# First attention stage and feed-forward stage merged into one program on a Trainium2 core

## The chip, the cores and the metric

The kernel runs on one core of a Trainium2 chip. The metric is the device time of one execution in microseconds (us), a median of several runs. Engines are named as the profile names them: PE is the matrix engine, PEld its weight load, DVE the vector engine, ACT the scalar engine, POOL is GpSimd, SP issues the transfers.

## The reference, cut to what matters

Four blocks are applied one after the other to x of shape (8, 256, 512), each with cross-attention to ctx of the same shape. All is float32.

```python
# L0: attention with 16 heads of 32, then a feed-forward block
h = layer_norm(x, ln1_w, ln1_b)
q, k, v = h @ q_w + q_b, ctx @ k_w + k_b, ctx @ v_w + v_b
x = x + softmax(q k^T / sqrt(32) + mask) v @ cproj_w + cproj_b
x = x + gelu(layer_norm(x, ln2_w, ln2_b) @ fc_w + fc_b) @ proj_w + proj_b   # 512 -> 2048 -> 512
# L1: single-head attention; L2: 32 query heads on 8 key heads, post-norm; L3: 16 heads, gated
```

The change concerns the seam between the two lines of L0 that update x.

## The kernel before, in words

`build` runs six phases in order: `setup_phase`, `attention_phase` (L0), `mlp_phase` (the feed-forward stage), `single_head_phase` (L1), `attention_phase` (L2) and `attention_phase` (L3). Each opens a block with one program for each engine, takes its own on-chip memory and semaphores from a `Buffers` object, and ends with a clear of its semaphores and a barrier of all engines (`Buffers.clear`, L66). Between phases x goes through memory in DRAM (`hid[0]` and so on). Each engine works off its own list strictly in order; the order is written out by hand, and semaphores tie the lists together.

Products are made exact enough by splitting each operand in two: ACT writes the high part (`high`, `high_weights`), DVE subtracts it from the source for the low part (`low`, `low_weights`), and PE adds up the three products of `PAIRS`.

`attention_phase` works on one batch of 256 rows in each body, as a software pipeline: body v does the front of batch v (turn x and ctx, q, k, v, and the split heads through DRAM), the back of batch v-1 (scores, softmax, times V) and the output product of batch v-2. The first two and last three bodies stand written out, the middle ones are a loop. So body 8 (NB) has a back and an output, and body 9 (NB + 1) only an output: y is transposed (`turn`, L752), ACT and DVE split it (L462, L578), and `token_product("O", t)` (L761) runs for both halves, with `add_output` (L722) in between, since both use one bank. Within a body the four head groups are steps g = 0 to 3; scores run two steps and the transposes of the softmax three steps behind. In body 8, therefore, steps 0 and 1 hold DVE's maxima (L630) and ACT's exponentials (L505), steps 0 to 2 the transposes of the softmax (L843) with the copies to PTb by ACT (L490) and DVE (L607), and each step a product with V (L813), a copy to OTs (L485) and a division (`divide`, L704 and L706). SP loads xres (L374) and stores the output of the batch before (L380) once `add_output` is done.

`mlp_phase` takes blocks of 512 rows (four tiles), `bodies` four of them. At its start SP loads x, the first of eight weight units (1 MB each, alternately a quarter of fc_w and of proj_w, into two stage buffers), three rows, and the next unit. DVE takes the statistics (`norm_stats`, L1065), POOL computes rstd (L1004), DVE subtracts and scales in place (`norm_apply`, L1075), POOL multiplies by and adds the norm's rows tile by tile (`norm_rows`, L1009 and L1011), PE turns each tile (L1128), and ACT and DVE split it (L1032, L1088). Then for each of 16 column groups j, `up` (L1144) makes 12 products, ACT applies gelu (L1050), ACT and DVE split the result (L1053, L1106), and `down` (L1158) adds 12 products to the output three groups later (LAG). The weight units are split by `high_weights` (L1028) and `low_weights` (L1084), three ahead of the loop and the rest at fixed columns of block 0 (`split_at`). Loading into a stage waits for the split of the unit before it in that stage:

```python
for j in range(1, len(wunits)):
    wait(sp, sem["w_lo"], j - 1)
    sp.dma_start(stage[j % 2], wunits[j][0]).then_inc(sem[f"w_in{j % 2}"], 16)
```

Of the kernel before, what the change touches and what calls it, by code (L numbers as in the profile page):

```python
# [9 lines left out]

# [12 lines left out]
P = 128  # L23
D = 512
KC = D // P
NB = 8
# [22 lines left out]
class Buffers:  # L49


    def __init__(self, nc, ctx, tag):
        self.nc, self.ctx, self.tag, self.sems = nc, ctx, tag, []

        ctx.callback(self.clear)

    def sb(self, name, shape, dt=F32):
        return self.ctx.enter_context(self.nc.sbuf_tensor(f"{self.tag}_{name}", shape, dt))
# [5 lines left out]
    def clear(self):  # L64
        self.nc.clear_and_free_semaphores(self.sems)
        self.nc.all_engine_barrier()  # L66


def setup_phase(nc, c, A):

    with ExitStack() as ctx:
        al = Buffers(nc, ctx, "set")
        stage = al.sb("vec_rows", [32, P])
        m8 = al.sb("m8", [NB, S], U8)
        m0, m1 = c["mask_rows"]
        any_key, guard = al.sb("any_key", [NB, 1]), al.sb("guard", [NB, 1])
# [36 lines left out]
        def _(dve):  # L113
# [17 lines left out]
            nc.vector.tensor_scalar(m1[:], m0[:], guard[:, 0:1], None, ALU.add).then_inc(m1_done, 1)  # L131


def attention_phase(nc, c, A, L):
# [25 lines left out]
    with ExitStack() as ctx:  # L160
        al = Buffers(nc, ctx, L["tag"])
        wq = al.sb("wq", [P, 2, KC, D], F32R)
        wk = al.sb("wk", [P, 2, KC, NK], F32R)
        wv = al.sb("wv", [P, 2, KC, NK], F32R)
        wo = al.sb("wo", [P, 2, KC, D], F32R)
        xin = al.sb("xin", [P, TT, D])
        cin = al.sb("cin", [P, TT, D])
        norm = al.sb("norm", [P, TT, D]) if has_ln else None
        xsrc = norm if ln_x else xin
        csrc = norm if ln_c else cin  # L170
        xT = al.sb("xT", [P, 2, KC, S], F32R)
        cT = al.sb("cT", [P, 2, KC, S], F32R)
        yT = al.sb("yT", [P, 2, KC, S], F32R)
        NE = 2 if GQA else 4
        E = al.sb("E", [P, 2, NE, S], F32R)
        EK = al.sb("EK", [P, 2, S], F32R) if GQA else None
        if GQA:
            qst = al.sb("qst", [KROWS, STEPS, HS, S], F32R)
            kst = al.sb("kst", [KROWS, STEPS, 2, S], F32R)
            V = al.sb("V", [P, TT, NK // HD, 32])  # L180
            mask_next, maskN = al.sb("mask_next", [P, TT, S]), al.sb("maskN", [P, TT, S])
        else:
            st = al.sb("st", [P, STEPS, HS, 2, S], F32R)
            V = al.sb("V", [P, TT, D])
        Pb = al.sb("Pb", [P, TT, HS, S])
        PTb = al.sb("PTb", [P, 2, TT, HS, S])
        OTs = al.sb("OTs", [P, BANK])
        y = al.sb("y", [P, TT, D])
        xres = al.sb("xres", [P, TT, D])
        xo = al.sb("xo", [P, TT, D])  # L190
        rows = {n: al.sb(f"row{i}", [P, w]) for i, (n, _, w) in enumerate(L["rows"])}
        negmax = al.sb("negmax", [P, TT, HS])
        nposmax = al.sb("nposmax", [P, TT, HS])
        sums = al.sb("sums", [P, STEPS, TT, HS])
        rcp2 = al.sb("rcp", [P, 2, 16])
        dummy = al.sb("dummy", [P, UNITS + 1])
        eps = al.sb("eps", [P, TT])
        stats = al.sb("stats", [P, TT, 6])
        mv = al.sb("mv", [P, TT, 2])
        veps = al.sb("veps", [P, TT])  # L200
        rstd = al.sb("rstd", [P, TT])
        pstats = al.sb("pstats", [P, TT, 6])
        pmv = al.sb("pmv", [P, TT, 2])
        pveps = al.sb("pveps", [P, TT])
        prstd = al.sb("prstd", [P, TT])
        gate = al.sb("gate", [P, 2])

        sem = {}
        for n in ("w_in0 w_in1 w_in2 row_in norm_in gate_in gate_done wT_mm w_hi w_lo x_in c_in xres_in mask_in out_st ek_w "
                  "pe_T act_hi dve_T pe_qk act_e dve_e pe_a dve_max act_exp pe_pt act_pt dve_pt pe_pv act_ot "  # L210
                  "dve_bs dve_mv pool_ve pool_rs dve_xn pool_g pool_b pool_res dve_rc dve_pbs dve_pmv "
                  "eps_set pool_pve pool_prs dve_pxn pool_pg pool_out ones_done dve_mask").split():
            sem[n] = al.sem(n)
        e_written = [al.sem(f"e_written{i}") for i in range(2)]
        stacked = [al.sem(f"stacked{g}") for g in range(STEPS)]
        block = ctx.enter_context(nc.Block())
# [3 lines left out]
        lead = ["c", 0, 1, "x"] if ln_x else ["x", 0, 1, "c"] if ln_c else ["x", "c", 0, 1]  # L220
        early = [r for r in L["rows"] if has_ln and r[0] in ("g", "b")]
        late = [r for r in L["rows"] if r not in early]
# [3 lines left out]
        LOOP = 2  # L226

        front, back, outp, nxt = (lambda v: v < NB), (lambda v: 1 <= v <= NB), (lambda v: v >= 2), (lambda v: v < NB - 1)

        def items(v):  # L230
            if v < 0:
                return [(k, t) for k in lead if k in ("x", "c") for t in range(TT)]
            has = {"y": outp(v), "O": outp(v), "BT": back(v), "V": front(v), "x": nxt(v), "c": nxt(v)}
            out = [k for k in T_BANK if has[k[0]]]
            return out

        def count(v, of=len):

            return sum(of(items(w)) for w in range(-1, v))

        def turned(seq):
            return sum(k in "xyc" for k, _ in seq)

        def ahead(v, u, of=len):

            return u * of(items(LOOP)) + count(LOOP, of) if v == LOOP else count(v, of)

        def item_no(v, u, key):
            return ahead(v, u) + items(v).index(key)

        def turn_no(v, u, key):
            return ahead(v, u, turned) + turned(items(v)[:items(v).index(key)])

        def before_in_bank(v, u, key):

            seq = items(v)
            i = seq.index(key)
            same = [j for j in range(i) if T_BANK[seq[j]] == T_BANK[key]]
            if same:
                return ahead(v, u) + same[-1] + 1  # L260
            prev = items(v - 1)
            same = [j for j, k in enumerate(prev) if T_BANK[k] == T_BANK[key]]
            return ahead(v, u) - (len(prev) - 1 - same[-1]) if same else ahead(v, u)

        def bodies(eng, body):

            body(0, 0, None, None, 0)
            body(1, 1, 0, None, 0)
            with eng.Fori(0, NB - 1 - LOOP) as u:
                body(LOOP, u + 2, u + 1, u, u)  # L270
            body(NB - 1, NB - 1, NB - 2, NB - 3, 0)
            body(NB, None, NB - 1, NB - 2, 0)
            body(NB + 1, None, None, NB - 1, 0)

        def back_step(vf, vb, g, lag):

            b, gg = (vf, g - lag) if g >= lag else (vb, g - lag + STEPS)
            return None if b is None else (b, gg)

        def unit(b, g, i):  # L280

            return b * (STEPS * UNITS) + (g * UNITS + i)


        wunits = [("q", A[L["wq"]], wq, D, L["qscale"]), ("k", A[L["wk"]], wk, NK, 1.0),
                  ("v", A[L["wv"]], wv, NK, 1.0), ("o", A[L["wo"]], wo, D, L["oscale"])]

        flat = PTb[:].rearrange("p i a b c -> p (i a b c)")
        stages = [Pb[:].rearrange("p a b c -> p (a b c)")[:, 0:KC * D], flat[:, 0:KC * D], flat[:, KC * D:2 * KC * D]]

        def stage_of(j, n):
            return stages[j % 3][:, 0:KC * n].rearrange("p (k n) -> p k n", k=KC)

        n_reads = 6 if GQA else 5

        @block.sync
        def _(sp):
            first = {"x": lambda: sp.dma_start(xin[:], rows_of(x_in, 0)).then_inc(sem["x_in"], 16),
                     "c": lambda: sp.dma_start(cin[:], rows_of(ctx_in, 0)).then_inc(sem["c_in"], 16)}
            for k in ("x", "c") if ln_x else ("c", "x"):  # L300

                first[k]()
            for j, (_, src, _, n, _) in enumerate(wunits):
                if j == 1:
                    for r, rsrc, w in early:
                        sp.dma_start(rows[r][:], A[rsrc].partition_broadcast(P)).then_inc(sem["norm_in"], 16)
                if j == 3:
                    for r, rsrc, w in late:
                        sp.dma_start(rows[r][:], A[rsrc].partition_broadcast(P)).then_inc(sem["row_in"], 16)
                    if L["oscale"] is None:  # L310
# [5 lines left out]
            def body(v, vf, vb, vo, u):  # L316
# [14 lines left out]
                for g in range(STEPS):  # L331
                    if not F:
                        continue
# [1200 lines left out]
```

## Time and profile before

| | us |
|---|---|
| median of 3 runs | 1938.69 (1938.04 to 1941.86) |
| the profiled execution, its time | 1939.85 |
| the profiled execution, its span | 1937.9 |
| PE busy in the span | 1737.8 (90%) |
| DVE, ACT, POOL busy | 1059.4, 959.2, 281.9 |

The span runs from the first to the last instruction of the profiled execution; the time also holds what lies around it. "Busy" counts only instructions that compute; a PE that is busy is not always at its peak. Times in the timeline are from the span's start. The granted clock of PE is a share of its full speed.

### The profile page before, as it was taken

What the parts mean: (1) busy time and instruction counts of PE and PEld (TensorE: products, weight loads), DVE (VectorE), ACT (ScalarE), POOL (GpSimd) and SP (SyncE); (2) the same over time, 40 slices, a digit from 0 to 9 for tenths busy, and PEclk for the clock granted to TensorE, in tenths of its full rate; (3) what the DMA queues carried; (4) which work ended last, traced back from release to release, by engine and by line L of the source; (5) the groups of instructions that cost most, each with busy time, mean ns of one, the idle gap of its engine ahead of it and who ended that gap; (6) DMA issues with size and microseconds to landing.
All of it is one profiled execution on the core that took longest, in us unless ns stands there. A gap on an engine that the chain in (4) does not pass through costs nothing. (4 is left out here: it accounts for less than half of the span.)

```text
span 1937.9 us, 34883 instructions
## 1 busy us (share of the span) xinstructions
PE 1737.8 (90%) x11889; PEld 1414.0 (73%) x11889; DVE 1059.4 (55%) x2932; ACT 959.2 (49%) x2488; POOL 281.9 (15%) x248
## 2 busy tenths in 40 slices
PE   4999999848999999699985899999999489999997
PEld 3777778737888888569975677777776377888885
DVE  5666666544422321124434778888786366666654
ACT  3656555625222222122324777777776156655653
POOL 3111112021312211000001001110111411111100
PEclk9999999978999999899995999999998699999999
DMA  6545555433110110313226333434332355555552
GB/s 205 160 144 163 162 166 166 131 115 130 44 66 12 53 44 1 114 38 127 97 79 173 93 95 103 111 77 97 93 89 45 132 183 159 163 167 153 163 148 82
DMA packets 129183, 220.20 MB, mean 114 GB/s; under 512 B 12397, under 2 KB 47690, under 8 KB 129098
## 3 DMA queue, kind: packets, MB, share of 16 engines
q1 hardware_dynamic: 129098, 219.09, 37.7%
q8 instruction: 51, 0.84, 0.2%
q14 instruction: 34, 0.28, 0.1%
HBM read 153.96 MB, written 65.08 MB: 113 GB/s over the span
## 5 line engine op out<-in xcount | busy, mean ns | idle before, releaser
L505 ACT ACTIVATE l_Pb<-ps,l_negmax 128x256 f32<-128x256 f32 x512 | 235.6, 473 | 204.8 <-DVE l_negmax L630 204.8
L607 DVE COPY l_PTb<-ps 128x512 f32<-128x512 f32 x256 | 176.3, 689 | 274.1 <-PE ps L843 273.8
L843 PEld LDWEIGHTS ps<-ident,l_Pb 128*128 128x128 f32 x2048 | 223.1, 142 | 104.5 <-issue 90.6
L843 PE MATMUL ps<-ident,l_Pb 128*128 128x128 f32 x2048 | 283.3, 282 | 1.3 <-ACT l_PTb L490 1.3
L502 ACT ACTIVATE l_Pb<-l_Pb,l_negmax 128x256 f32<-128x256 f32 x512 | 218.5, 497 | 94.3 <-DVE l_negmax L625 93.8
L793 PE MATMUL ps<-l_xT,l_wq 128*128 128x256 f32 x1152 | 216.3, 309 | 20.1 <-DVE l_E L682 6.1
L793 PEld LDWEIGHTS ps<-l_xT,l_wq 128*128 128x128 f32 x1152 | 166.9, 198 | 33.6 <-DVE l_E L682 12.7
L625 DVE CUSTOM_DVE_ANT_0 l_Pb<-ps,l_maskN 128x256 f32<-128x256 f32 x512 | 187.1, 420 | 1.0 <-issue 0.9
L1158 PE MATMUL ps<-mlp_w,mlp_gT 128*128 128x512 f32 x768 | 185.8, 391 | 0.0
L1144 PE MATMUL ps<-mlp_xT,mlp_w 128*128 128x512 f32 x768 | 184.5, 392 | 1.4 <-DVE mlp_xT L1088 1.4
L490 ACT ACTIVATE l_PTb<-ps 128x512 f32<-128x512 f32 x256 | 151.5, 592 | 60.2 <-PE ps L843 58.1
L630 DVE TENSOR_REDUCE l_negmax<-ps 128x2 f32<-128x512 f32 x256 | 164.2, 681 | 23.0 <-PE ps L872 23.0
L1144 PEld LDWEIGHTS ps<-mlp_xT,mlp_w 128*128 128x128 f32 x768 | 145.5, 190 | 32.2 <-DVE mlp_xT L1088 1.8
L761 PE MATMUL ps<-l_wo,l_yT 128*128 128x512 f32 x576 | 158.7, 406 | 9.2 <-DVE l_yT L578 5.0
L813 PE MATMUL ps<-l_PTb,l_V 128*32 128x256 f32 x2048 | 163.4, 393 | 3.1 <-DVE l_y L706 2.3
L1158 PEld LDWEIGHTS ps<-mlp_w,mlp_gT 128*128 128x128 f32 x768 | 143.3, 188 | 29.3
L1106 DVE TENSOR_TENSOR mlp_gT<-mlp_gf,mlp_gT 128x512 fp32r<-128x512 f32 x64 | 50.8, 799 | 206.7 <-ACT mlp_gT L1053 206.7
L1050 ACT ACTIVATE mlp_gf<-ps,cols 128x512 f32<-128x512 f32 x64 | 44.1, 689 | 220.9 <-PE ps L1144 220.9
L761 PE MATMUL ps<-l_wv,l_cT 128*128 128x512 f32 (+1 forms) x576 | 126.3, 358 | 15.2 <-DVE l_V L666 5.5
L793 PE MATMUL ps<-l_cT,l_wk 128*128 128x256 f32 x864 | 132.8, 290 | 0.0
L761 PEld LDWEIGHTS ps<-l_wo,l_yT 128*128 128x128 f32 x576 | 104.2, 196 | 27.1 <-DVE l_yT L578 5.6
L793 PEld LDWEIGHTS ps<-l_cT,l_wk 128*128 128x128 f32 x864 | 121.5, 199 | 3.3
(167 smaller groups left out, 2408.8 us busy)
## 6 DMA issues: line engine op xcount, KB each, us to landing
split<-l_E SPq DMA_DIRECT2D x64, 512.0 KB, 2.6
l_st<-split SPq DMA_DIRECT2D x128, 256.0 KB
l_cin<-in_ctx SPq DMA_DIRECT2D x32, 512.0 KB, 5.1
l_st<-split SPq DMA_DIRECT2D x128, 128.0 KB
hidden<-l_xo SPq DMA_DIRECT2D x24, 512.0 KB, 3.1
l_xin<-hidden SPq DMA_DIRECT2D x24, 512.0 KB, 4.1
l_xres<-hidden SPq DMA_DIRECT2D x24, 512.0 KB, 4.7
l_qst<-split SPq DMA_DIRECT2D x96, 128.0 KB
```

The source lines that it names most:

```text
L490: nc.scalar.activation(PTb[:, sp_[1] % 2, 0, 2 * p:2 * p + 2, :], ps[:, B_PT, :].rearrange("p (h s) -> p h s", h=2), ACT.Copy).then_inc(se ...
L502: last = nc.scalar.activation(Pb[:, t, h], Pb[:, t, h], ACT.Exp, bias=negmax[:, t, h:h + 1], scale=-1.0)
L505: last = nc.scalar.activation(Pb[:, t, h], ps[:, B_A + t, (h % 2) * S:(h % 2 + 1) * S], ACT.Exp, bias=negmax[:, t, h:h + 1], accum_out=sum ...
L607: nc.vector.tensor_copy(PTb[:, sp_[1] % 2, 1, 2 * p:2 * p + 2, :], ps[:, B_PT + 1, :].rearrange("p (h s) -> p h s", h=2)).then_inc(sem["dv ...
L625: last = nc.vector.tensor_tensor_reduce(Pb[:, t, h], ps[:, B_A + t, (h % 2) * S:(h % 2 + 1) * S], maskN[:, t, :], -1.0, 3.0e38, ALU.add, A ...
L630: nc.vector.tensor_reduce(negmax[:, t, 2 * p:2 * p + 2], ps[:, B_A + t, :].rearrange("p (h s) -> p h s", h=2), AX_X, ALU.max, negate=True) ...
L761: last = nc.tensor.matmul(ps[:, T_BANK[kind, t], 0:width], aT[:, a, k, t * P:(t + 1) * P], w[:, b, k, :], start=(m == 0), stop=(m == NM - 1))
L793: last = nc.tensor.matmul(ps[:, B_QK, col0:col0 + S], w[:, a, k, n0:n0 + P], aT[:, h, k, :], start=(i == 0), stop=(i == NM - 1))
L813: last = nc.tensor.matmul(ps[32 * j:32 * j + 32, B_OT, w * S:(w + 1) * S], lhsT, PTb[:, g % 2, kt, 4 * w + j, :], start=(kt == 0), stop=(k ...
L843: last = nc.tensor.transpose(ps[:, B_PT + kt, hh * S + t * P:hh * S + (t + 1) * P], Pb[:, t, 2 * p + hh, kt * P:(kt + 1) * P], ident[:])
L1144: last = nc.tensor.matmul(ps[:, B_F + j % F_RING, :], w1[:, wa, k, j * P:(j + 1) * P], xT[:, xa, k, :], start=(a == 0 and k == 0), stop=(a ...
L1158: last = nc.tensor.matmul(ps[:, B_O + t, :], gT[:, ga, j % G_RING, t * P:(t + 1) * P], w2[:, wa, j, :], start=(a == 0 and j == 0), stop=(a ...
```

## The change

The phase functions no longer open a block. They give back a `Phase` with one function for each engine, and `run` puts the functions of one or more phases into one block, followed by one clear and one barrier. L0's attention and the feed-forward stage go into one block; the others each have their own, as before. Tiles are placed at hand-written addresses (`L0_AT`, `MLP_AT`), so that the feed-forward stage's first tiles lie where the attention's front tiles were: its first weight quarters on wq and wk, its stages on wv, its x on xin and cin, its xT on norm, xT and cT. w1, w2 and gT become separate tiles for each quarter or ring place. Semaphores that a kind of attention doesn't use are no longer taken.

The attention stage then calls parts of the next stage at fixed points (`ph.then`):

- SP: at the end of body 7 it loads x of block 0, weight unit 0, the rows and unit 1 (`sync_head` part 0); at the end of body 8 units 2 and 3 (part 1). The rest of the units follow behind the last store.
- POOL: in body 8 behind the addition to xres, the whole norm of block 0 (`gpsimd_head`).
- ACT: in body 8 after step 1 and step 2, `high_weights` 0 and 1; after the last step, the high parts of the four x tiles.
- DVE: in body 8 after step 0 the statistics, after step 1 `norm_apply` and `low_weights(0)`, after step 2 `low_weights(1)`, at the end the low parts of x.
- PE: at the end of body 8 the transposes of the four x tiles (`tensor_head`), each to a bank of its own; in body 9 `up` for column groups 0 and 1 after steps 0 and 1 (`tensor_fill`), so one ahead of each output product.

The diff, cut to its core and without changes of indentation alone:

```diff
 class Buffers:
-    def clear(self):
-        self.nc.clear_and_free_semaphores(self.sems)
-        self.nc.all_engine_barrier()
...
 # attention_phase, sync
+            if ph.then and v in (NB - 1, NB):
+                ph.then.sync_head(sp, v - (NB - 1))
...
+        if not ph.then:
             sp.wait_ge(sem["out_st"], 16 * NB)
 # attention_phase, gpsimd, in body behind the xres additions
+            if ph.then and v == NB:
+                ph.then.gpsimd_head(pool)
 # attention_phase, scalar and vector, at the end of each step g
+                if ph.then and v == NB:
+                    ph.then.scalar_head(act, g)
...
+                if ph.then and v == NB:
+                    ph.then.vector_head(dve, g)
 # attention_phase, scalar and vector, at the end of the body
+            if ph.then and v == NB:
+                ph.then.scalar_head(act, STEPS)
...
+            if ph.then and v == NB:
+                ph.then.vector_head(dve, STEPS)
 # attention_phase, tensor, at the end of each step g, and at the end of the body
+                if ph.then and v == NB + 1 and g < 2:
+                    ph.then.tensor_fill(pe, g)
...
+            if ph.then and v == NB:
+                ph.then.tensor_head(pe)
 # mlp_phase
-        w1 = al.sb("w1", [P, 2, KC, NJ * P], F32R)
-        w2 = al.sb("w2", [P, 2, NJ, D], F32R)
+    w1 = [al.sb(f"w1_{i}", [P, 2, KC, D], F32R) for i in range(4)]
+    w2 = [al.sb(f"w2_{i}", [P, 2, KC, D], F32R) for i in range(4)]
...
+    def load_weights(sp, j):
+
+        wait(sp, sem["w_lo"], j - 1)
+        sp.dma_start(stage[j % 2], wunits[j][0]).then_inc(sem[f"w_in{j % 2}"], 16)
+
+    def sync_head(sp, part):
+
+        if part == 0:
+            sp.wait_ge(prev.sem["pe_T"], prev.last_front)
+            sp.wait_ge(prev.sem["out_st"], 32)
             sp.dma_start(xin[:], rows4(x_in, 0)).then_inc(sem["x_in"], 16)
+            load_weights(sp, 0)
             for n, src in (("g", "L0_xattn_ln2_w"), ("b", "L0_xattn_ln2_b"), ("ob", "L0_xattn_proj_b")):
                 sp.dma_start(rows[n][:], A[src].partition_broadcast(P)).then_inc(sem["row_in"], 16)
+            load_weights(sp, 1)
+        else:
+            load_weights(sp, 2)
+            load_weights(sp, 3)
+
+    def sync(sp):
+        for j in range(4, len(wunits)):
+            load_weights(sp, j)
+        sp.wait_ge(prev.sem["out_st"], 16 * NB)
             sp.wait_ge(sem["w_lo"], len(wunits))
...
+    def gpsimd_head(pool):
+        nc.gpsimd.memset(eps[:], 1e-5).then_inc(sem["eps_set"], 1)
+        pool.wait_ge(sem["eps_set"], 1)
+        norm_rows(pool, 0)
...
+    def bank_of(n, t):
+
+        return B_F + t if isinstance(n, int) and n == 0 else B_T
+
+    def high_weights(act, j):
                 act.wait_ge(sem[f"w_in{j % 2}"], 16 * (j // 2 + 1))
+        if j == 4:
+
+            act.wait_ge(prev.sem["dve_T"], prev.evicted)
+            act.wait_ge(prev.sem["out_st"], 16 * NB)
...
+    def scalar_head(act, g):
+
+        if g in (1, 2):
+            high_weights(act, g - 1)
+        if g == STEPS:
             for t in range(T4):
+                high(act, 0, t)
+
+    def scalar(act):
+        high_weights(act, 2)
...
+    def vector_head(dve, g):
+
+        if g == 0:
+            norm_stats(dve, 0)
+        if g == 1:
+            norm_apply(dve, 0)
+            low_weights(dve, 0)
+        if g == 2:
+            low_weights(dve, 1)
+        if g == STEPS:
             for t in range(T4):
+                low(dve, 0, t)
+
+    def vector(dve):
+        low_weights(dve, 2)
...
+    FILLS = 2
+
+    def tensor_head(pe):
+
+        pe.wait_ge(prev.sem["act_exp"], prev.units)
+        pe.wait_ge(prev.sem["act_pt"], prev.pairs)
+        pe.wait_ge(prev.sem["dve_pt"], prev.pairs)
+        for t in range(T4):
+            turn(pe, 0, t)
+
+    def tensor_fill(pe, j):
+
+        if j == 0:
+            pe.wait_ge(sem["dve_x"], T4)
+        up(pe, 0, j)
...
 # down(pe, u, j, tiles), for j == 0 of block 0
+                if isinstance(u, int) and u == 0:
+                    pe.wait_ge(prev.sem["dve_T"], prev.evicted)
...
+L0_AT = {"wq": 0, "wk": 16384, "wv": 32768, "xin": 49152, "cin": 53248, "norm": 57344, "xT": 61440, "cT": 69632, "E": 77824,
+         "row0": 86016, "row1": 88064, "row2": 90112, "st": 92160, "V": 124928, "Pb": 129024, "PTb": 137216, "wo": 153600,
+         "yT": 169984, "OTs": 178176, "y": 180224, "xres": 184320, "xo": 188416, "row3": 192512}
+MLP_AT = {"w1_0": 0, "w2_0": 16384, "stage": 32768, "xo": 40960, "xin": 49152, "xT": 57344, "row_g": 73728, "row_b": 75776,
+          "row_ob": 77824, "gT0": 79872, "gT1": 83968, "gT2": 88064, "w1_1": 92160, "w2_1": 108544, "w1_2": 124928,
+          "w2_2": 141312, "w1_3": 157696, "w2_3": 174080, "gT3": 194560, "gf": 198656}
...
-            attention_phase(nc, c, A, l0)
-            mlp_phase(nc, c, A, hid[0], hid[1])
...
+        first = attention_phase(nc, c, A, l0, places("l0", L0_AT, SMALL, SMALL + 1600))
+        mlp = mlp_phase(nc, c, A, hid[0], hid[1], places("mlp", MLP_AT, SMALL + 1600), first)
+        first.then = mlp
+        run(first, mlp)
```

## Rows read from the trace of the kernel before

**Rows 1.** The page: the span, and the granted clock in 40 slices.

```profile
span 1937.9 us, 34883 instructions
...
PEclk9999999978999999899995999999998699999999
```

**Rows 2.** Windows around the seam: start, length, busy us, clock, DMA share, GB/s.

```profile
386.00:401.00 15.00, 14.70 (x118) 10.13 (x116) 8.73 (x17) 8.79 (x32) 0.00 (x0) 1.00 0.00 1
401.00:415.00 14.00, 8.78 (x34) 6.38 (x34) 3.30 (x6) 1.24 (x3) 2.50 (x2) 0.88 0.20 75
415.00:445.00 30.00, 4.41 (x17) 2.89 (x17) 11.65 (x18) 5.11 (x6) 13.73 (x11) 0.55 0.53 184
445.00:458.00 13.00, 13.00 (x49) 10.60 (x50) 7.75 (x5) 9.85 (x11) 0.00 (x0) 0.85 0.46 163
```

**Rows 3.** Waits from 386 to 446 us: total, times, longest.

```profile
PE ps L1128 <- POOL mlp_xin L1011: 22.8, 2, 19.2
```

**Rows 4.** Timeline, the attention stage's end and the next one's first load.

```profile
401.98 0.42 DVE L706 TENSOR_TENSOR l_y<-ps,l_rcp 128x256 f32<-128x256 f32 x1
...
405.22 4.31 PE L761 MATMUL ps<-l_wo,l_yT 128*128 128x512 f32 x12 [1.66 <-DVE l_yT L578]
...
410.51 2.96 PE L761 MATMUL ps<-l_wo,l_yT 128*128 128x512 f32 x12 [0.97 <-DVE l_xo L722]
...
418.21 0.38 SPq L971 DMA_DIRECT2D mlp_xin<-hidden  x1
```

**Rows 5.** Timeline, the feed-forward stage's start up to its steady state.

```profile
424.23 2.47 DVE L1065 BATCH_NORM_STATS2 mlp_stats<-mlp_xin 128x6 f32<-128x512 f32 x4 [10.03 <-DMA mlp_xin<-hidden]
...
426.84 0.28 DVE L1070 BATCH_NORM_AGGREGATE mlp_mv<-mlp_stats 128x2 f32<-128x6 f32 x3
426.93 1.91 ACT L1028 ACTIVATE mlp_w<-mlp_stage 128x2048 fp32r<-128x2048 f32 x1 [22.69 <-DMA mlp_stage<-in_L_xattn_fc_w]
...
427.56 1.02 POOL L1004 TENSOR_TENSOR mlp_rstd<-mlp_veps,half 128x4 f32<-128x4 f32 x1
428.61 2.86 DVE L1075 TENSOR_SCALAR mlp_xin<-mlp_xin,mlp_mv,mlp_rstd 128x512 f32<-128x512 f32 x4 [1.48 <-POOL mlp_rstd L1004]
...
431.39 3.34 DVE L1084 TENSOR_TENSOR mlp_w<-mlp_stage,mlp_w 128x2048 fp32r<-128x2048 f32 x1
432.55 3.31 POOL L1009 TENSOR_TENSOR mlp_xin<-mlp_xin,mlp_row_g 128x512 f32<-128x512 f32 x1
...
441.06 1.26 POOL L1011 TENSOR_TENSOR mlp_xin<-mlp_xin,mlp_row_b 128x512 f32<-128x512 f32 x1
...
444.97 13.04 PE L1144 MATMUL ps<-mlp_xT,mlp_w 128*128 128x512 f32 x48 [1.41 <-DVE mlp_xT L1088]
...
446.02 2.29 DVE L1084 TENSOR_TENSOR mlp_w<-mlp_xo,mlp_w 128x2048 fp32r<-128x2048 f32 x1 [1.11 <-ACT mlp_w L1028]
...
457.85 2.88 PE L1158 MATMUL ps<-mlp_w,mlp_gT 128*128 128x512 f32 x12
...
460.57 2.88 PE L1144 MATMUL ps<-mlp_xT,mlp_w 128*128 128x512 f32 x12
```

**Rows 6.** Timeline, body 7's store and steps 0 to 2 of body 8.

```profile
378.04 0.50 SPq L380 DMA_DIRECT2D hidden<-l_xo  x1
...
386.74 0.43 DVE L706 TENSOR_TENSOR l_y<-ps,l_rcp 128x256 f32<-128x256 f32 x1
...
387.82 0.69 DVE L607 COPY l_PTb<-ps 128x512 f32<-128x512 f32 x1 [0.66 <-PE ps L843]
...
389.15 0.47 ACT L505 ACTIVATE l_Pb<-ps,l_negmax 128x256 f32<-128x256 f32 x1 [0.77 <-DVE l_negmax L630]
...
394.16 0.48 ACT L505 ACTIVATE l_Pb<-ps,l_negmax 128x256 f32<-128x256 f32 x1
394.27 0.42 DVE L706 TENSOR_TENSOR l_y<-ps,l_rcp 128x256 f32<-128x256 f32 x1
...
395.15 0.69 DVE L607 COPY l_PTb<-ps 128x512 f32<-128x512 f32 x1 [0.45 <-PE ps L843]
```

More of the change, by code:

```diff
@@ new lines, in attention_phase @@
+    if has_ln:
+        signals += "norm_in dve_bs dve_mv pool_ve pool_rs dve_xn pool_g pool_b "
+    if post_ln:
+        signals += "dve_pbs dve_pmv pool_pve pool_prs dve_pxn pool_pg pool_out "
+    if GQA:
+        signals += "mask_in ek_w dve_mask "
+    if W_T:
+        signals += "gate_in gate_done wT_mm "
+    for n in signals.split():
+        sem[n] = al.sem(n)
+    e_written = [al.sem(f"e_written{i}") for i in range(2)]
+    stacked = [al.sem(f"stacked{g}") for g in range(STEPS)]
+    lead = ["c", 0, 1, "x"] if ln_x else ["x", 0, 1, "c"] if ln_c else ["x", "c", 0, 1]
@@ new lines, in attention_phase, with items @@
+    early = [r for r in L["rows"] if has_ln and r[0] in ("g", "b")]
+    late = [r for r in L["rows"] if r not in early]
+    LOOP = 2
+    front, back, outp, nxt = (lambda v: v < NB), (lambda v: 1 <= v <= NB), (lambda v: v >= 2), (lambda v: v < NB - 1)
+    def items(v):
+        if v < 0:
+            return [(k, t) for k in lead if k in ("x", "c") for t in range(TT)]
+        has = {"y": outp(v), "O": outp(v), "BT": back(v), "V": front(v), "x": nxt(v), "c": nxt(v)}
+        out = [k for k in T_BANK if has[k[0]]]
+        return out
@@ new lines, in count, with turned, ahead, item_no @@
+    def count(v, of=len):
+        return sum(of(items(w)) for w in range(-1, v))
+    def turned(seq):
+        return sum(k in "xyc" for k, _ in seq)
+    def ahead(v, u, of=len):
+        return u * of(items(LOOP)) + count(LOOP, of) if v == LOOP else count(v, of)
+    def item_no(v, u, key):
+        return ahead(v, u) + items(v).index(key)
+    def turn_no(v, u, key):
+        return ahead(v, u, turned) + turned(items(v)[:items(v).index(key)])
+    def before_in_bank(v, u, key):
+        seq = items(v)
+        i = seq.index(key)
+        same = [j for j in range(i) if T_BANK[seq[j]] == T_BANK[key]]
+        if same:
+            return ahead(v, u) + same[-1] + 1
+        prev = items(v - 1)
+        same = [j for j, k in enumerate(prev) if T_BANK[k] == T_BANK[key]]
+        return ahead(v, u) - (len(prev) - 1 - same[-1]) if same else ahead(v, u)
@@ L214, in attention_phase @@
[L214 to L263, printed above, removed]
@@ L919, in mlp_phase @@
+        bodies(pe, body)
+    ph.sync, ph.gpsimd, ph.scalar, ph.vector, ph.tensor = sync, gpsimd, scalar, vector, tensor
+    ph.sem = sem
+    ph.last_front = item_no(NB - 1, 0, ("V", 1)) + 1
+    ph.evicted = count(NB + 2)
+    ph.pairs, ph.units = NB * STEPS * NPAIR, NB * STEPS * UNITS
+    return ph
+def mlp_phase(nc, c, A, x_in, x_out, al, prev):
     NJ = INNER // P
@@ new lines, in tensor, with body @@
+    def tensor(pe):
+        def body(u, N):
+            if not (isinstance(u, int) and u == 0):
+                pe.wait_ge(sem["dve_x"], u * T4 + T4)
+            for j in range(NJ):
+                if not (isinstance(u, int) and u == 0 and j < FILLS):
+                    up(pe, u, j)
+                if j >= LAG:
+                    down(pe, u, j - LAG, range(T4))
+            for i in range(LAG):
+                for half in range(2):
+                    if N and 2 * i + half < T4:
+                        turn(pe, u + 1, 2 * i + half)
+                    down(pe, u, NJ - LAG + i, range(2 * half, 2 * half + 2))
+        bodies(pe, body)
@@ L1461, in build @@
+SMALL = 206848
+def build(nc, A, out):
     with ExitStack() as ctx:
```

2075 lines of the change are left out of this document (1031 added, 1044 removed).

## The prediction

> **What bounds the kernel now.** I read the page first: the span and the granted clock along it [rows 1]. PE is busy nearly everywhere; the slice from 388 to 436 us has a clock of 7 tenths, and only two slices much later have less. The stage windows place the cause [rows 2]. From 415 to 445 us PE works 4.4 us of 30 at a granted clock of 0.55, while DVE, ACT and POOL are far from full too. That stretch is the seam between the first attention stage and the feed-forward stage. The waits name what PE stood still for: the layer norm's last pass on POOL, L1011 [rows 3]. So the seam is a chain of latencies, and the timeline gives its links.
>
> The attention drain ends with y ready at 402.40 us, the first output product from 405.22 (cold, 4.31 us) and the second until 413.47; then come the store, the barrier and SP's first load of the next stage at 418.21 [rows 4]. In the next stage x arrives 6.0 us later (424.23), the statistics are done at 427.12, rstd at 428.58, DVE subtracts from 428.61, POOL's eight passes end at 442.32, and the first of PE's up-products starts at 444.97 [rows 5]. From there PE has no gap: the first four up groups take 12.88 us up to the first down group at 457.85, and after it a group of 12 starts every 2.72 us [rows 5]. Whatever brings 457.85 forward is kept to the end, since the rest of the feed-forward stage is PE's own rate and the later stages start behind it.
>
> **The change, part by part.** *Removed:* the barrier, and with it the serial order load, norm, first product after the last store. *Added work:* none to speak of; memory is placed by hand, some semaphores go, the two weight arrays and gT become separate tiles with the same shapes per instruction. I cost these at nothing, as operands, sizes and counts stay; what they'd cost if not is rival 4.
>
> *Loads.* SP issues x, the first weight stage, three rows and the second weight stage right behind the store at 378.04 [rows 6], so x goes out at 378.6. In the seam x took 6.0 us and the weight stage behind it 8.3 us (418.64, that is behind L971's issue, to 426.93) [rows 4, 5]. Two 0.5 MB transfers are ahead of it now; 6.0 to 8.3 us gives 384.6 to 386.9, and DVE comes to it at 387.17, behind the divide [rows 6]. No stall, then; the bound above is twice 6.0 us, since as much as x's 1 MB is in flight ahead of it: 390.6, which costs 3.4.
>
> *DVE in step 0 and 1 of body NB.* The statistics take 2.89 us (424.23 to 427.12). DVE has 0.65 us idle there, so the copy at 387.82 and the maxima that ACT's exponentials wait for at 389.15 move by 2.3 us [rows 6]. ACT's exponentials end at 394.64 and the divide at 394.69 [rows 6]; the latter becomes 397.0. ACT has 0.77 us idle ahead of 389.15 [rows 6], and if each of the two pairs gives back as much, the shift is 0.8; I take 2.3, which counts none of it. The norm's own scalar step on POOL (about 1.3 us) is over long before.
>
> *The norm and the weight split in step 1.* norm_apply goes 397.0 to 399.9 (2.86), then low_weights(0), 2.29 us free or 3.34 beside POOL, until 402.2 or 403.2 [rows 5]. Its input is ACT's high_weights(0), 1.9 us behind the exponentials, from about 396.5 to 398.4, in time. Behind these two in DVE's queue stands the PTb copy of the last head group, 395.15 before [rows 6], and PE's transposes of the next pair stand behind that. So the attention's own drain is late by 7 to 8 us: copy 403, second copy 404 to 405, output addition about 405.5, divide 2 about 406.5, low_weights(1) until 409, divide 3 until 409.6 where it was 402.40. ACT's second high_weights lies in the same interval.
>
> *POOL.* In the seam it needed 13.71 us from DVE's first subtraction (428.61) to its last pass (442.32), one weight split in it [rows 5]. The same from 397.0 ends at 410.7. A pass takes 1.26 us free and took 3.31 beside that split, 2.05 more [rows 5], and the second split (406.6 to 409) now falls into the passes as well: 412.7. A rule bears on this. The Trainium skill, "SBUF — State Buffer", section "Who interferes with whom", says that a DVE instruction with two SBUF inputs and a GpSimd instruction that reads SBUF exclude each other for the whole instruction. The split is such an instruction, and the trace agrees, 3.31 against 1.26 us. By the rule the second split costs the same again, 412.7; if only the seam's one counts, 410.7 and 2 us more gained.
>
> *PE's order.* tensor_head stands in PE's queue ahead of y's transposes and both output products; it waits for all of POOL's tiles. So the last batch's output now waits for the next stage's norm: y, ready at 409.6, is turned only behind the fourth tile, at 413.8. The 3.1 us between 409.6 and 412.7 are the cover of all of DVE's insertions; past it they'd be paid. From the last pass to the first up-product it was 2.65 us (442.32 to 444.97) [rows 5], y's transposes (1.1 us) fitting in: first up at 415.4. From there PE does the four up groups, cold start included (12.88), and two output products, each 2.72 at full rate: 433.7 for the first down group. ACT's and DVE's work on y lies under up 0, the output addition of O0 under up 1, SP's stages 2 and 3 (issued about 407 and 409) land by 417. low_weights(2) stands behind the last output addition, 428.5 to 431, and up 4 (436.4) needs it. Weight unit 4 waits for it and for the final store: loaded 431 to 436, split by 438 on ACT; the product that its delay would hit next is up 6 (447), 9 us later. The stages' loads are thus no bound.
>
> *Sum.* 457.85 - 433.7 = 24.1 us. Said by parts: POOL's end moves 442.32 to 412.7, 29.6 us; minus 5.44 us of output products that now lie behind it. The clock: the products pay a cold start once in either kernel. Before, O0 took 4.31 against 2.96 for O1 [rows 4] and the first four ups 12.88 against 10.88; I keep the 2.0 in the sum and count the 1.4 of O0 as lost to the drain's new stalls (about 3 us near 401, 4 us near 409). The windows stand at 1.00 (386 to 401), 0.88, 0.55, 0.85 [rows 2], so a stall of some 3 us may cost nothing and one of 19 surely does. The Trainium skill, "TensorE: Matmul & The Clock Gate", section "What's actually happening", says the throttled state is the default and activity releases it; the trace agrees with 0.55 in the seam. By it the drain's stalls could put O0 at half rate as well, 1.4 us less gained.
>
> The profiled execution is 1939.85 us with a span of 1937.9; the span becomes 1913.8. The median of three runs, 1938.69, is 1.2 below the profiled time. The forecast for the median is 1938.69 - 24.1 = 1914.6.
>
> **The likeliest one's own range.** Best: the shift on DVE is 0.8 us and not 2.3, and no second block on POOL (2.05), 3.6 better: 1911. Worst: x late by 3.4 us, O0 cold (1.4): 1919.5.
>
> **The rivals.**
> 1. *Attention's drain becomes the bound.* DVE's additions (2.89, 2.86, two splits up to 3.34) delay y past 412.7. For it: all of them stand ahead of work that PE waits for. Against: 3.1 us of cover. With both splits at 3.34 (2.1), x 3.4 late and PE's drain work at half rate (some 4 us in its 401 to 412), y is at 419.1 and is turned by 420.2; the first down is 18.3 behind that, 438.5, or 440 with O0 cold: 1919 to 1921, and a few us beyond if the copies queue deeper. Chance 0.15.
> 2. *POOL is done sooner or the drain is hardly late*: low_weights(0) waits on ACT and lets POOL's passes through, DVE's work falls in idle time. POOL's passes free are 8 x 1.26 = 10.1 us, behind a norm_apply at 395.5 and its 1.0 us of lead: 406.6; then y decides, at about 408 with the shift of 0.8, and the first up is at 409.4 with y's 1.1 us of transposes: 6 us better, 1908.6. Chance 0.10.
> 3. *The gain is given back by the weights.* Unit 4's chain (last addition, low_weights(2), load, store landed, ACT) would have to be late by over 9 us. Five us late still costs nothing; 15 late costs 6: 1920. Chance 0.05, mostly inside the range.
> 4. *Slower: the new places and tiles slow PE's operands.* 1,536 products of the feed-forward stage at 227 ns (2.72 us over 12) [rows 5]: from 16 ns each (7%) on they eat the 24 us; at 10% 35 us, 1950. Nothing in the trace shows a reading that depends on the place. Chance 0.04.
> 5. *The change doesn't do what it says*: x lands so late or the head waits so long that the seam only shifts, gain under 4 us. PE would have to start its ups at 435, 20 us later than summed. Chance 0.02.
>
> **How the numbers follow.** The forecast's case has 0.64. Range: 1908 to 1923; below lies half of rival 2, above a part of rivals 1 and 3 and all of 4 and 5, together under 0.2. A measurement can tell about 0.2%, 3.9 us, from no change. Faster by more 0.94 (forecast, rivals 1 to 3), within 0.02 (rival 5), slower 0.04 (rival 4).
>
> **What would show it.** First up-product near 415.4, between y's transposes and O0; the first down group near 433.7; DVE without a gap in the norm's subtraction and the first weight split (L1075 and L1084 before) from 397 to 403 and the PTb copy behind it; two POOL passes of about 3.3 us; POOL's last pass ending near 412.7; a store of the last batch near 428 where it was 414; afterwards a group every 2.72 us, unchanged. Wrong it would be if the copy of x held DVE at 387, if y came after POOL's last tile, or if the groups' 2.72 us changed.

## The result: 23 us faster

| | before | after |
|---|---|---|
| median | 1938.93 us (4 runs, 1938.04 to 1941.86) | 1915.92 us (4 runs, 1911.84 to 1918.24) |
| profiled execution | 1939.85 us, span 1937.9 | 1913.98 us, span 1912.2 |
| PE busy | 1737.8 us (90%) | 1730.8 us (91%) |

The ratio is 0.9876, with a 95% interval of 0.9854 to 0.9899, so 19.6 to 28.3 us less. The forecast was 1914.6 in a range of 1908 to 1923: the time lies 1.3 us from it. The way there was not quite the one summed: POOL did not set the seam's end, and two terms were off in opposite directions.

The page after: span, PE's busy tenths and its clock, in the same 40 slices. The slice that had 7 tenths of clock in [rows 1] now has 9.

```profile
span 1912.2 us, 34859 instructions
...
PE   4999999989999999699957899999998499999997
...
PEclk9999999999999999799977999999999699999999
```

The windows of the seam after; columns as in [rows 2].

```profile
376.00:401.00 25.00, 19.16 (x138) 13.62 (x138) 20.23 (x36) 16.27 (x45) 8.92 (x9) 0.93 0.63 216
401.00:413.50 12.50, 7.88 (x54) 6.06 (x54) 9.54 (x14) 3.53 (x7) 9.41 (x7) 0.86 0.37 139
413.50:430.00 16.50, 16.46 (x73) 13.63 (x73) 7.12 (x7) 8.97 (x9) 0.31 (x1) 1.00 0.38 133
```

The 30 us of [rows 2] in which PE worked 4.4 us at 0.55 are gone. In their place stands a drain in which DVE is busy 20.2 of 25 us and 9.5 of 12.5, and a first stretch of products at full clock (413.5 to 430).

The timeline after, from body 7's store to the first down group; it answers to [rows 4 to 6].

```profile
376.26 0.47 SPq L403 DMA_DIRECT2D hidden<-l_xo  x1
376.83 0.41 SPq L1021 DMA_DIRECT2D mlp_xin<-hidden  x1
...
385.72 2.47 DVE L1128 BATCH_NORM_STATS2 mlp_stats<-mlp_xin 128x6 f32<-128x512 f32 x4 [0.34 <-DMA mlp_xin<-hidden]
...
389.82 0.47 ACT L531 ACTIVATE l_Pb<-ps,l_negmax 128x256 f32<-128x256 f32 x1 [3.22 <-DVE l_negmax L659]
...
394.65 0.42 DVE L739 TENSOR_TENSOR l_y<-ps,l_rcp 128x256 f32<-128x256 f32 x1
395.00 3.83 DVE L1138 TENSOR_SCALAR mlp_xin<-mlp_xin,mlp_mv,mlp_rstd 128x512 f32<-128x512 f32 x4
...
398.74 3.35 DVE L1144 TENSOR_TENSOR mlp_w<-mlp_stage,mlp_w 128x2048 fp32r<-128x2048 f32 x1
400.02 3.20 POOL L1061 TENSOR_TENSOR mlp_xin<-mlp_xin,mlp_row_b 128x512 f32<-128x512 f32 x1
402.02 0.68 DVE L636 COPY l_PTb<-ps 128x512 f32<-128x512 f32 x1
...
402.84 1.09 PE L875 MATMUL ps<-ident,l_Pb 128*128 128x128 f32 x4 [4.79 <-DVE l_PTb L636]
...
403.58 2.65 PE L793 MATMUL ps<-l_wo,l_yT 128*128 128x512 f32 x6
...
407.12 1.26 POOL L1061 TENSOR_TENSOR mlp_xin<-mlp_xin,mlp_row_b 128x512 f32<-128x512 f32 x1
...
407.45 3.08 DVE L1144 TENSOR_TENSOR mlp_w<-mlp_xo,mlp_w 128x2048 fp32r<-128x2048 f32 x1
...
408.05 0.41 PE L947 MATMUL ps<-ident,l_OTs 128*128 128x128 f32 x2 [0.59 <-ACT l_OTs L511]
...
408.29 1.93 PE L1197 MATMUL ps<-ident,mlp_xin 128*128 128x128 f32 x16
...
410.67 0.42 DVE L739 TENSOR_TENSOR l_y<-ps,l_rcp 128x256 f32<-128x256 f32 x1
411.01 2.47 DVE L1148 TENSOR_TENSOR mlp_xT<-ps,mlp_xT 128x512 fp32r<-128x512 f32 x4
...
413.54 3.02 PE L1210 MATMUL ps<-mlp_xT,mlp_w 128*128 128x512 f32 x12 [1.30 <-DVE mlp_xT L1148]
...
416.40 2.88 PE L793 MATMUL ps<-l_wo,l_yT 128*128 128x512 f32 x12
...
430.00 2.88 PE L1227 MATMUL ps<-mlp_w,mlp_gT 128*128 128x512 f32 x12
```

Body 7's store was issued at 378.04 before [rows 6] and at 376.26 after. Nothing had been changed ahead of it, and among the kernels run here it lies anywhere from 376.2 to 378.95. I therefore count the seam from that store. The first up-product then moves from 66.93 us behind it to 37.28, and the first down group from 79.81 to 53.74: 26.1 us from the seam. The span is 25.7 us shorter: 26.1 in the seam, 1.8 ahead of it, 2.2 lost again behind it. The median, over runs that spread by 6 us, moves by 23.0.

### The profile page after: what moved, and what is told of

It reads as the page before. It is cut to its first block and busy times, and to the rows that moved or that the text cites. A ratio compares the mean times of both kernels' runs of the same rounds, so it can differ in the third digit from the quotient of the medians.

```text
span 1912.2 us, 34859 instructions
## 1 busy us (share of the span) xinstructions
PE 1730.8 (91%) x11889; PEld 1408.3 (74%) x11889; DVE 1060.2 (55%) x2932; ACT 958.5 (50%) x2488; POOL 281.9 (15%) x248
```

## The experiments

A table first. The up-product and the down group are from the profiled execution, in us behind body 7's store; the median is over all runs. "Ratio" is against the kernel before as it ran beside each group of kernels: its medians there were 1940.50 (places_only to no_fill), 1939.64 (after_again to splits_late) and 1939.78 (the last two), while the table's first line is from the runs of the result.

| kernel | first up-product | first down group | median, us | ratio, 95% |
|---|---|---|---|---|
| before | 66.93 | 79.81 | 1938.93 | |
| places_only | 68.24 | 81.69 | 1940.51 | 0.9999 (0.9990 to 1.0009) |
| merge_only | 64.36 | 78.15 | 1938.54 | 0.9997 (0.9985 to 1.0008) |
| loads_early | 56.44 | 69.52 | 1930.63 | 0.9949 (0.9932 to 0.9965) |
| no_fill | 46.79 | 57.67 | 1919.89 | 0.9897 (0.9880 to 0.9913) |
| the changed kernel | 37.28 | 53.74 | 1915.92 | 0.9876 (0.9854 to 0.9899) |
| after_again | 37.18 | 53.63 | 1915.76 | 0.9876 (0.9859 to 0.9892) |
| pool_short | 38.13 | 54.59 | 1912.06 | 0.9869 (0.9846 to 0.9892) |
| split1_late | 36.42 | 52.87 | 1919.04 | 0.9886 (0.9867 to 0.9905) |
| splits_late | 36.09 | 52.66 | 1912.72 | 0.9858 (0.9839 to 0.9876) |
| splits_late_pool_short | 32.63 | 49.08 | 1910.33 | 0.9844 (0.9829 to 0.9859) |
| norm_body7 | 29.45 | 45.90 | 1907.01 | 0.9828 (0.9811 to 0.9846) |

In no_fill both output products stand ahead of the first up-product, so only its down group compares with the changed kernel's.

**places_only.** The new tiles and addresses, two blocks.

```diff
-        first.then = mlp
-        run(first, mlp)
+        run(first)
+        run(mlp)
 # and the heads' instructions stand in mlp_phase's own functions, in the order of before
```

> The changed kernel's tiles, addresses and separate weight tiles, but two blocks with the barrier between, and no part of the second stage inside the first. Theory (the gain is overlap alone): same as before within 0.2%, 1938.7, a group of 12 products every 2.72 us. Rival (new places slow or speed operands): off by more than 4 us, and the 2.72 us change.

The ratio is 0.9999 within 0.1%, and groups start every 2.72 us (470.46, 473.18). Rival 4 of the prediction is out: places cost nothing that the time shows.

```profile
470.46 2.88 PE L1215 MATMUL ps<-mlp_w,mlp_gT 128*128 128x512 f32 x12
473.18 2.88 PE L1200 MATMUL ps<-mlp_xT,mlp_w 128*128 128x512 f32 x12
```

The seam itself is 1.9 us longer than before (81.69 against 79.81), with no instruction moved. Of this 1.4 us arise from 8.6 to 13.1 us behind the store, where PE's granted clock is 0.62 and was 1.00 before (eight transposes of the softmax take 1.97 us and took 1.09). The windows, before and in places_only; columns as in [rows 2]:

```profile
386.64:391.14 4.50, 4.50 (x37) 3.37 (x34) 2.37 (x5) 3.73 (x16) 0.00 (x0) 1.00 0.00 0
...
386.49:390.99 4.50, 4.50 (x22) 3.85 (x18) 2.36 (x5) 2.92 (x12) 0.00 (x0) 0.62 0.00 0
```

That stretch stands at 0.62 in merge_only, no_fill, the changed kernel and after_again too, at 0.66 in norm_body7, and at 1.00 in the other five, of which pool_short, splits_late and splits_late_pool_short have 0.79 to 0.82 in the 4.9 us behind it. So a difference of up to 2 us between two seams, each from one profile, is not by itself shown to come from the edit.

**merge_only.** One block, nothing moved ahead.

```diff
-            if ph.then and v in (NB - 1, NB):
-                ph.then.sync_head(sp, v - (NB - 1))
 # all other hooks of ph.then go too; mlp_phase's functions begin with the heads
```

> One block without the barrier, but every instruction of the second stage stands behind the first stage in each engine's list. Theory: SP issues x's load right behind the last store, 3.6 us sooner than at 418.21, and the whole chain behind it moves by that: 1935.1. Rival (the barrier is most of the gain): 10 us or more. Rival (the barrier was hidden): under 1 us.

From the last store to SP's load of x it is 0.5 us where it was 4.0 before, 3.5 sooner, as expected. Against the kernel before only 1.7 us of this reached the first down group. Against places_only, which has the same tiles and the same slow stretch in its drain (last transpose at 24.65 us in both, 23.26 before), it is 3.5 us (78.15 and 81.69). The ratio doesn't tell it from no change; its interval ends at 2.9 us less, so the expected 3.6 us are missed in time. The first line is of the kernel before, the others are of merge_only:

```profile
414.23 0.38 SPq L380 DMA_DIRECT2D hidden<-l_xo  x1
...
412.56 0.38 SPq L403 DMA_DIRECT2D hidden<-l_xo  x1
413.04 0.41 SPq L1005 DMA_DIRECT2D mlp_xin<-hidden  x1
...
423.73 1.91 DVE L1130 TENSOR_SCALAR mlp_xin<-mlp_xin,mlp_mv,mlp_rstd 128x512 f32<-128x512 f32 x4 [1.48 <-POOL mlp_rstd L1040]
425.15 3.82 POOL L1045 TENSOR_TENSOR mlp_xin<-mlp_xin,mlp_row_g 128x512 f32<-128x512 f32 x1 [1.45 <-DMA mlp_row_ob<-in_L_xattn_proj_b]
425.56 2.28 DVE L1136 TENSOR_TENSOR mlp_w<-mlp_stage,mlp_w 128x2048 fp32r<-128x2048 f32 x1
...
440.60 13.96 PE L1208 MATMUL ps<-mlp_xT,mlp_w 128*128 128x512 f32 x48 [1.41 <-DVE mlp_xT L1140]
```

Two losses stand in the timeline: POOL waits for the rows and its first pass then runs into weight split 0 (3.82 us), and the four cold up groups take 13.8 us where [rows 5] has 12.9. The barrier by itself was worth 1.7 to 3.5 us of the seam, by the kernel compared with, and nothing that the time shows.

**loads_early.** As merge_only, but SP's hooks are kept.

```diff
 # attention_phase, sync: as in the changed kernel
             if ph.then and v in (NB - 1, NB):
                 ph.then.sync_head(sp, v - (NB - 1))
 # the hooks of POOL, ACT, DVE and PE go; mlp_phase's functions begin with those heads
```

> One block, and SP's loads placed as in the changed kernel; all computing of the second stage stands behind the first. Theory: the statistics start right behind the last output addition, at 414.2 and not 424.2, so 10.0 us of the gain, 1928.7; the other 13 us need the norm inside the drain. Rival (loads beside the drain delay its own transfers): under 8 us and body 8 longer.

The statistics start behind the last output addition, at 414.10, and the seam is 10.3 us shorter; the median says 9.9, against the 1940.50 beside it. Body 8 keeps its length: the drain's last transpose starts 23.2 us behind the store, 23.3 before. As expected.

```profile
413.49 0.69 DVE L745 TENSOR_TENSOR l_xo<-ps,l_xres 128x512 f32<-128x512 f32 x1 [3.19 <-PE ps L783]
414.10 2.46 DVE L1120 BATCH_NORM_STATS2 mlp_stats<-mlp_xin 128x6 f32<-128x512 f32 x4
```

**no_fill.** The changed kernel, its two up groups behind the output products.

```diff
-                if ph.then and v == NB + 1 and g < 2:
-                    ph.then.tensor_fill(pe, g)
...
-    FILLS = 2
+    FILLS = 0
```

> The changed kernel without the two up groups ahead of the output products; all 16 follow them. Theory: PE waits for y's split before the first output product (1.2 us) and for the output addition between the two (1.1 us): 2.3 us slower than the changed kernel. Rival (the fills only delay the last store, which hides nothing): the same or faster.

The seam is 3.9 us longer (57.67 against 53.74), more than the 2.3 expected. The waits came as expected: 2.58 us ahead of the first output product, where the changed kernel waits 1.30 ahead of its first up-product, and 0.97 ahead of the second, 2.3 us more in all. But the first output product also runs at about half rate behind its wait, at a granted clock of 0.63:

```profile
416.54 4.53 PE L793 MATMUL ps<-l_wo,l_yT 128*128 128x512 f32 x12 [2.58 <-DVE l_yT L607]
422.04 2.96 PE L793 MATMUL ps<-l_wo,l_yT 128*128 128x512 f32 x12 [0.97 <-DVE l_xo L755]
...
416.50:421.10 4.60, 4.53 (x12) 3.10 (x12) 0.00 (x0) 3.20 (x2) 0.00 (x0) 0.63 0.51 188
```

So the fills (the two up groups ahead of the output products) saved the waits and 1.6 us of clock on top. The last line is a window, columns as in [rows 2].

**pool_short**, with **after_again** beside it. It asks whether POOL's last pass releases PE, which was the prediction's core. The kernel leaves out POOL's four additions of the norm's bias in block 0. The expectation below calls that bias zero, but in the reference's inputs it is not; pool_short and splits_late_pool_short therefore compute something else than the reference and serve to time the chain only.

```diff
+            if isinstance(n, int) and n == 0:
+                nc.gpsimd.tensor_tensor(xin[:, t], xin[:, t], rows["g"][:], ALU.mult).then_inc(sem["pool_b"], 1)
+                continue
```

> The changed kernel unchanged, beside the next three on the same chip. 1915.9 as measured.

> POOL's four additions of the norm's bias left out for block 0 (the bias is zero), so POOL's chain is four passes of 1.27 us shorter, 5 us. Theory P (the prediction's: POOL's last pass releases PE): the first up-product comes 4 to 5 us sooner. Theory D (DVE's queue releases it: weight split 1, divide 3 and then the low parts of x): under 0.5 us.

POOL is done at 404.83, 28.0 us behind the store where it was 32.1, and the first up-product comes no sooner (38.13 against 37.28). Theory P falls: the expected 4 to 5 us are not there. The trace of the changed kernel says the same, as PE turns the x tiles at 408.29 right behind the drain's last transpose, with no wait for POOL. The intervals of the two times overlap (0.9869 and 0.9876). The test is less clean than its result: pool_short's drain ended 2.3 us later (last transpose 34.1 us behind the store, 31.8 in the changed kernel), with an output half at 2.91 us and the last products with V at 1.84 where the changed kernel has 2.65 and 1.07. From that transpose to the first up-product it was 1.4 us shorter, 4.1 against 5.5, with split 1 free of POOL's pass (2.28 us, not 3.08). So that nothing changed is a sum of two shifts.

```profile
397.26 7.57 POOL L1060 TENSOR_TENSOR mlp_xin<-mlp_xin,mlp_row_g 128x512 f32<-128x512 f32 x4 [6.26 <-DVE mlp_xin L1141]
...
403.62 0.68 DVE L636 COPY l_PTb<-ps 128x512 f32<-128x512 f32 x1
...
404.45 1.09 PE L875 MATMUL ps<-ident,l_Pb 128*128 128x128 f32 x4 [4.25 <-DVE l_PTb L636]
...
411.14 1.93 PE L1200 MATMUL ps<-ident,mlp_xin 128*128 128x128 f32 x16
```

The reader is to see that x's tiles have been ready for 6 us when PE turns them at 411.14: PE is in its own queue, behind the drain, and the drain is behind DVE's copy.

**split1_late.** Weight split 1 behind y's low part.

```diff
+                if ph.then and v == NB + 1 and g == 0:
+                    ph.then.vector_head(dve, 5)
...
-        if g == 2:
+        if g == 5:
             low_weights(dve, 1)
```

> Weight split 1 on DVE moved from behind step 2 of body 8 to behind y's low part in body 9, where DVE idled 4.7 us. Theory P: POOL's chain is as it was, no change. Theory D: divide 3 and the low parts of x come about 2 us sooner, and so does the first up-product; 1.5 to 2.5 us faster than the changed kernel.

The first up-product comes 0.9 us sooner, under the 1.5 to 2.5 of theory D and within what two profiles differ by without an edit, and the time shows nothing. What the trace does show is the end of the chain. Without the split in front, DVE works off x's low parts as fast as PE's turns and ACT's high parts supply them, and that chain from the drain's last transpose is 4.1 us (411.29 to 415.37) where it was 5.5 (408.05 to 413.54); the drain up to there took 0.5 us longer:

```profile
411.29 0.41 PE L949 MATMUL ps<-ident,l_OTs 128*128 128x128 f32 x2 [0.59 <-ACT l_OTs L511]
411.54 1.93 PE L1199 MATMUL ps<-ident,mlp_xin 128*128 128x128 f32 x16
...
415.37 3.02 PE L1212 MATMUL ps<-mlp_xT,mlp_w 128*128 128x512 f32 x12 [1.02 <-DVE mlp_xT L1150]
```

**splits_late.** Split 0 leaves step 1 as well.

```diff
         if g == 1:
             norm_apply(dve, 0)
-            low_weights(dve, 0)
         if g == 2:
-            low_weights(dve, 1)
+            low_weights(dve, 0)
+        if g == 5:
+            low_weights(dve, 1)
```

> Both weight splits moved: split 0 from step 1 to behind step 2 of body 8, split 1 behind y's low part in body 9. Theory D: the copy of the softmax that PE waits 4.8 us for comes 3.3 us sooner, then the drain ends sooner until POOL's last pass (about 408 on its clock) decides: first up-product about 410.2 where it was 413.5, 3.3 us faster than the changed kernel. Theory P: no change or slower, since POOL is then held by split 0.

The drain's last transpose starts 28.4 us behind the store where it was 31.8, 3.4 sooner, as theory D says; PE's wait for the copy is down from 4.79 to 1.19 us. But of that only 1.2 us reach the first up-product. Now POOL does decide, held by split 0, and PE waits for it:

```profile
403.97 3.27 DVE L1146 TENSOR_TENSOR mlp_w<-mlp_stage,mlp_w 128x2048 fp32r<-128x2048 f32 x1
...
405.05 3.32 POOL L1061 TENSOR_TENSOR mlp_xin<-mlp_xin,mlp_row_g 128x512 f32<-128x512 f32 x1
...
409.76 1.11 PE L1200 MATMUL ps<-ident,mlp_xin 128*128 128x128 f32 x4 [3.45 <-POOL mlp_xin L1063]
```

**splits_late_pool_short.** Both edits together.

> splits_late with POOL's four additions of the norm's bias left out for block 0. With the splits late PE waited 3.4 us for POOL's last pass, so here the same cut that did nothing to the changed kernel should help: first up-product 2.5 to 3.5 us sooner than in splits_late (36.1 behind body 7's store). Rival (POOL never decides): under 0.5 us.

The first up-product comes at 32.63, 3.5 us sooner than in splits_late. The same cut on POOL brought the changed kernel's first up-product no gain. So in the changed kernel the drain and DVE's queue decided, and POOL was the next bound. In splits_late, where split 0 held POOL's end back by 1.4 us (33.5 behind the store, 32.1 in the changed kernel), that bound was met after 1.2 us.

**norm_body7.** The norm leaves the drain; the weight splits stand as in splits_late.

```diff
+            if ph.then and v == NB - 1:
+                ph.then.sync_head(sp, -1)                # x and the norm's rows, at the start of body 7
...
+                if ph.then and v == NB - 1 and g in (1, 2):
+                    ph.then.vector_head(dve, 5 + g)      # statistics, norm_apply
...
-            if ph.then and v == NB:
+            if ph.then and v == NB - 1:
                 ph.then.gpsimd_head(pool)
...
-MLP_AT = {"w1_0": 0, "w2_0": 16384, "stage": 32768, "xo": 40960, "xin": 49152, "xT": 57344, "row_g": 73728, "row_b": 75776,
+MLP_AT = {"w1_0": 0, "w2_0": 16384, "stage": 32768, "xo": 40960, "xin": 49152, "row_g": 57344, "row_b": 59392, "xT": 61440,
 # weight splits as in splits_late
```

> The norm moved out of the drain: x and the norm's two rows are loaded at the start of body 7, the statistics and norm_apply stand in steps 1 and 2 of body 7 on DVE and POOL's passes in body 7, the rows' places moved for it; weight split 0 behind step 2 of body 8, split 1 behind y's low part in body 9. Theory (the norm's work on DVE and its chain to POOL hold the drain and the first up-product): the drain's last transpose comes some 6 us sooner than in the changed kernel, no wait on POOL is left, first up-product 28 to 30 us behind body 7's store where it was 37.3; 7 to 9 us faster, about 1908. Rival (the drain is set by its own chain, or body 7 grows by as much): under 3 us faster.

The first up-product comes at 29.45, 7.8 us sooner than in the changed kernel, and the median is 1907.01, 8.8 us less than after_again's; the intervals (0.9811 to 0.9846 against 0.9859 to 0.9892) don't touch. It beats both kernels. Two edits are in it: against splits_late, which has the later weight splits alone, the first up-product comes 6.6 us sooner and the median is 5.7 us less, and there the intervals just overlap (0.9839 to 0.9876 for splits_late). The drain is again nearly as short as before: its last transpose starts 24.7 us behind the store, where it was 23.3 before (401.30) and 31.8 in the changed kernel; places_only and merge_only, with the same slow stretch, have 24.65. PE waits for no copy in it.

```profile
376.94 0.47 SPq L405 DMA_DIRECT2D hidden<-l_xo  x1
...
401.09 2.28 DVE L1159 TENSOR_TENSOR mlp_w<-mlp_stage,mlp_w 128x2048 fp32r<-128x2048 f32 x1
...
401.69 0.41 PE L953 MATMUL ps<-ident,l_OTs 128*128 128x128 f32 x2 [0.59 <-ACT l_OTs L513]
...
406.39 3.02 PE L1226 MATMUL ps<-mlp_xT,mlp_w 128*128 128x512 f32 x12 [1.30 <-DVE mlp_xT L1163]
```

Body 7 paid 0.9 us for it: from body 6's store to body 7's it took 45.8 us where it took 44.9 in the kernel before and in the changed one.

## Why the prediction was right, and where it was not

The time was met, and the path to it was not: one step named the wrong engine, and the misses around it cancelled, which is luck. To compare, 1.78 us are added to times of the changed kernel, the lead that it had at body 7's store.

- *Loads.* x went out at 378.6 (376.83 + 1.78) as forecast and took 8.6 to 8.9 us, just past the 6.0 to 8.3 taken. DVE waited 0.34 us. Right in what matters: no stall.
- *Statistics.* The exponentials moved by 2.4 us (389.15 to 391.6) and the divide ended at 396.85; 2.3 and 397.0 were taken. Right.
- *norm_apply.* 3.83 us, and 2.86 had been taken from [rows 5]. Two of its four instructions took about 1.5 us, as one did in the seam before, and the free ones about 0.5. The narrowed timeline of the changed kernel shows the first two together and the last:

```profile
395.00 0.99 DVE L1138 TENSOR_SCALAR mlp_xin<-mlp_xin,mlp_mv,mlp_rstd 128x512 f32<-128x512 f32 x2
...
397.34 1.48 DVE L1138 TENSOR_SCALAR mlp_xin<-mlp_xin,mlp_mv,mlp_rstd 128x512 f32<-128x512 f32 x1
```

  It is held by POOL's passes, which the prediction counted only against the weight splits: in merge_only, where POOL waited for the rows, all four took 1.91 us.
- *The drain, later by 7 to 8 us.* Its division ended at 412.9 where it ended at 402.4: 10.5 us late. The missing 3.3: norm_apply's 1.0, about 1.4 for transposes and an output half at half rate behind the 4.79 us stall (1.09 and 2.65 us, where a warm PE took 0.66 and 1.64), and the rest split 1 at 3.08 and not 2.29 us, held at its start by a pass of POOL. The half rate and the longer splits stood among the prediction's bounds and not in its sum; norm_apply's part stood nowhere.
- *POOL's last pass at 412.7, and it decides.* This step failed. POOL ended at 410.2, as the drain was so late that split 1 began only beside POOL's last pass: one pass took 3.20 us, and two of 3.3 had been forecast. And it did not decide: PE waited for the drain's last transpose and for DVE's low parts of x, and with less work on POOL the up-product came no sooner (pool_short). The forecast's "cover" of 3.1 us between y and POOL was used up to the last by the drain; rival 1 was what happened, without its price. That two misses nearly met is luck: POOL 2.5 us early, y 3.3 us late, and the first up-product at 415.3, forecast 415.4.
- *The two output products and four up groups, 18.3 us.* They took 16.46. The 2.0 us of cold start in the sum didn't come: PE had just done 24 transposes, then waited only 1.30 us, and its clock was 1.00 from 413.5 on. In no_fill the wait in that place was 2.58 us, and the clock behind it was 0.63. This term was too large by 1.9 us, and it is why the seam gave 26.1 us and not 24.1.
- *Weight units.* Unit 4 landed at 436.7 and was split on ACT by 438.6, where 436 and 438 had been summed, and PE had no gap. Rival 3 did not come.
- *Places and tiles at nothing.* Shown by places_only's time, within 0.1%.
- *What the barrier gave:* the sum had it inside one chain. It is 1.7 us against the kernel before, 3.5 against places_only, and not measurable in time; the loads alone are 8.6 us more (of which 1.4 are the slow stretch that merge_only has and loads_early has not), and the norm, the splits and the fills in the drain the other 15.8, of which the fills are 3.9.

The rule on who blocks whom held in the changed kernel: split 0 took 3.35 us and the pass behind it 3.20. The Trainium skill, "SBUF — State Buffer", section "Who interferes with whom", also says that the order of issue decides which of the two blocks: by that rule split 1 should wait for the pass that began 0.33 us ahead of it, and the trace agrees (407.12 against 407.45; 3.08 us and not 2.29, while the pass kept its 1.26). In merge_only the order of the starts does not tell it: the pass at 425.15 began 0.41 us ahead of the split at 425.56, and yet the pass took 3.82 us and the split kept its 2.28. That pass had begun beside the last of DVE's four subtractions, which ended at 425.64; whether this is the reason is not shown.

## What to carry to other kernels

When the next stage's work is put into a drain, the drain's own chain gets longer by what stands in the queue of the engine it waits for, and by that engine's contention: 10.5 us here. The four pieces on DVE took 13.1 us (2.89, 3.83, 3.35, 3.08), where 10.3 were counted for them, and DVE's idle time covered a part. Put such work one stage earlier, where PE has its own to do: the norm and the later splits together cost 0.9 us there and brought the first up-product 7.8 us sooner, of which the later splits alone had given 1.2. Test which of two nearly equal chains decides by shortening each by itself and then both; shortening one showed nothing until the other was out of the way.

## What was not expected of the hardware

- DVE's subtract-and-scale of 128x512 took about 0.5 us alone and about 1.5 us when a POOL pass over the same kind of tile ran beside it.
- One and the same stretch ahead of any edit ended at 376.2 to 376.8 us in some kernels' profiles and at 377.9 to 379 in others, and single kernels' runs spread by 1 to 10 us. The spread goes with PE's granted clock: over the first 376 us it is 0.99 in the kernel before and 1.00 in the changed one, and of merge_only's ten runs the fastest (1934.51 us) had 0.961 and the slowest (1943.98) 0.954. What sets the clock's dips was not tried.
- So effects of 1 to 2 us show neither in the times nor, with certainty, in the seam of one profile, which is 1.9 us longer in places_only than before. At that size only a single link can be read: a wait, or the length of one instruction.
